# First attention: the query projection of 12 of 16 head pairs as Strassen block products, seven for eight

### Which function is being tuned?

```python
q = (latents @ Wq).reshape(b, q_len, N_KV_HEADS, N_GROUPS, HEAD_DIM)
k = (hidden_states @ Wk).reshape(b, kv_len, N_KV_HEADS, HEAD_DIM)
v = (hidden_states @ Wv).reshape(b, kv_len, N_KV_HEADS, HEAD_DIM)
scores = jnp.einsum('bqhgd,bkhd->bhgqk', q, k) * scale
attn = jax.nn.softmax(scores.astype(jnp.float32), axis=-1)
out = jnp.einsum('bhgqk,bkhd->bqhgd', attn, v)
return out.reshape(b, q_len, N_HEADS * HEAD_DIM) @ Wo
...
x = x + _L0_xattn_ref(_layernorm(x), ctx_4096, ...)
x = x + _L0_ffn_ref(_layernorm(x), ...)
x = x + _L1_xattn_ref(_layernorm(x), ctx_4096, ...)
x = x + _L1_ffn_ref(_layernorm(x), ...)
```

### What was edited?

From pair 4 on, the two heads' queries are one 2 x 2 block product: the weights in blocks of 256 input features (first or second half) by one head, the normed tokens in blocks of 256 features by 512 tokens. Seven block products (six matmuls of 512 columns each) replace eight. The four sums of token blocks are formed once, by DVE and ACT in steps 4 to 15, in buffers that are free by then: `T1` in place of a block of the normed tokens, `T2` in the context buffers, `T3` in `brow` and in the second output buffer, `T4` in a stage buffer. POOL forms four sums of weight blocks for each pair and splits seven factors of 256 columns. DVE forms the queries from the products with seven additions per pair, ACT copies the first product. The output of P x V has one buffer in place of two, and the Wo product of a step comes one step earlier. The bias rows and the router weights come into their buffers later. In the second attention one POOL operation on 511 columns has another form.

```diff
+        factor = wq.rearrange("p z j c -> p z (j c)").rearrange("p z (s c) -> p z s c", s=4)
+        wsum = [flat[:, CW * m:CW * m + CW] for m in range(4)]
+        u_sum = [kv_val[:, n, :] for n in range(2)]
+        c_sum = bb_bc[:]
+        t1_sum, t2_sum, t3_sum = token_sum[0], u_sum, c_sum
+        st_r = stage1.rearrange("p z r c -> p z (r c)").rearrange("p z (d t) -> p z d t", d=2)
+        first, second = slice(0, 512), slice(512, 1024)
+        T1 = [t_[:, 0:2, second] for t_ in (xnT_hi, xnT_lo)]
+        T2 = [t_[:].rearrange("p d t -> p (d t)").rearrange("p (d t) -> p d t", d=2) for t_ in (cT_hi, cT_lo)]
+        T3 = [brow[:], O[:, :, 1, :]]
+        T4 = [st_r[:, z] for z in range(2)]
+        BLOCKED = 4
+        def products(p, n):
+            return 4 * BLOCKED + 7 * (p - BLOCKED) + n
+        Q_DONE = products(PAIRS, 0)
...
             def load_wq(p, j):
-                wait(sp, a.wq_split[j], p)
+                if p <= BLOCKED:
+                    wait(sp, a.wq_split[j], p)
+                else:
+                    sp.wait_ge(a.factor, 7 * (p - 1 - BLOCKED) + (2, 5)[j])
...
+            sp.wait_ge(a.t_lo, 8)
+            sp.dma_start(rl_raw[:], rl).then_inc(rl_in, 16)
...
+                def split_factor(p, n, slot, src, free):
+                    m = 7 * (p - BLOCKED) + n
+                    pool.wait_ge(a.q, free)
+                    settled(pool)
+                    pool.tensor_scalar(factor[:, 0, slot, :], src, 1.0, 1.0, ALU.mult, ALU.mult).then_inc(a.factor_hi, 1)
+                    pool.wait_ge(a.factor_hi, m)
+                    pool.tensor_tensor(factor[:, 1, slot, :], src, factor[:, 0, slot, :],
+                                       ALU.subtract).then_inc(a.factor, 1)
+                def sum_weights(p):
+                    m = 4 * (p - BLOCKED)
+                    a11, a12, a21, a22 = [wq_raw[:, j, CW * d:CW * d + CW] for j in range(2) for d in range(2)]
+                    s1, s2, s3, s4 = wsum
+                    pool.wait_ge(a.wq_in[1], 16 * (p + 1))
+                    if isinstance(p, int) and p == BLOCKED:
+                        pool.wait_ge(a.wq_in[0], 16 * (p + 1))
+                    wait(pool, a.factor, 7 * (p - BLOCKED))
+                    pool.tensor_tensor(s1, a21, a22, ALU.add).then_inc(a.w_sum, 1)
+                    pool.tensor_tensor(s3, a11, a21, ALU.subtract).then_inc(a.w_sum, 1)
+                    pool.wait_ge(a.w_sum, m + 1)
+                    pool.tensor_tensor(s2, s1, a11, ALU.subtract).then_inc(a.w_sum, 1)
+                    pool.wait_ge(a.w_sum, m + 3)
+                    pool.tensor_tensor(s4, a12, s2, ALU.subtract).then_inc(a.w_sum, 1)
...
+                    if k % 4 == 2 and blocked and not (known and t + 2 >= STEPS):
+                        p = 2 * i + (k + 2) // 4
+                        pool.wait_ge(a.wq_in[0], 16 * (p + 1))
+                        split_factor(p, 1, 0, a11, products(p, -2))
+                    if k % 4 == 3 and blocked and not (known and t + 1 >= STEPS):
+                        p = 2 * i + (k + 1) // 4
+                        sum_weights(p)
+                        if known and t == 4 * BLOCKED - 1:
+                            split_factor(p, 1, 0, a11, 4 * BLOCKED - 1)
+                            split_factor(p, 2, 1, a12, 4 * BLOCKED - 1)
+                        else:
+                            split_factor(p, 2, 1, a12, products(p, -1))
+                            split_factor(p, 3, 2, wsum[1], products(p, 0))
+                    if k % 4 == 0 and blocked and not (known and t >= STEPS):
+                        p = 2 * i + k // 4
+                        if known and t == 4 * BLOCKED:
+                            split_factor(p, 3, 2, wsum[1], 4 * BLOCKED)
+                        split_factor(p, 4, 3, wsum[2], products(p, 0))
+                        split_factor(p, 5, 0, a22, products(p, 1))
+                    if k % 4 == 1 and blocked and not (known and t >= STEPS):
+                        p = 2 * i + k // 4
+                        split_factor(p, 6, 1, wsum[0], products(p, 2))
+                        split_factor(p, 7, 2, wsum[3], products(p, 3))
...
-                        pool.tensor_scalar(wq_raw[:, j, 1:D], wq_raw[:, j, 1:D], wq_raw[:, j, 0:1], 1.0, ALU.subtract,
-                                           ALU.mult).then_inc(a.wq_less, 1)
+                        pool.tensor_tensor(wq_raw[:, j, 1:D], wq_raw[:, j, 1:D], wq_raw[:, j, 0:1].to_broadcast([P, D - 1]),
+                                           ALU.subtract).then_inc(a.wq_less, 1)
...
+                    def query_hi(p_, n, j, half, src):
+                        act.wait_ge(a.block_sum, 7 * (p_ - BLOCKED) + (1, 4, 5, 7)[n])
+                        act.activation(Q[:, 0, j, 512 * half:512 * half + 512], src, ACT.Copy).then_inc(a.q_hi, 1)
                     for u in range(UNITS):
-                        if u == 3 and live(t):
+                        if blocked and k % 4 == 0 and u == 0:
+                            act.wait_ge(a.q, products(p, 1))
+                            act.wait_ge(a.q_lo, 4 * p)
+                            act.activation(u_sum[0], psQ[0][:], ACT.Copy).then_inc(a.p1, 1)
+                        if blocked and k % 4 == 0 and u == 2:
+                            query_hi(p, 0, 0, 0, c_sum)
+                        if blocked and k % 4 == 1 and u == 3:
+                            query_hi(p, 1, 1, 0, c_sum)
+                        if blocked and k % 4 == 2 and u == 2:
+                            query_hi(p, 2, 1, 1, u_sum[1])
+                        if blocked and k % 4 == 3 and u == 0:
+                            query_hi(p, 3, 0, 1, u_sum[0])
...
-                            wait(act, a.wo_sum, 2 * (s - 4))
-                            act.activation(O[:, 0, (k - 5) % 2, :], psO[:], ACT.Copy).then_inc(a.o_hi, 1)
+                            wait(act, a.wo_sum, 2 * (s - 3))
+                            act.activation(O[:, 0, 0, :], psO[:], ACT.Copy).then_inc(a.o_hi, 1)
...
+                act.wait_ge(a.q, 4 * BLOCKED)
+                for d in range(2):
+                    act.activation(T1[0][:, d], t1_sum[d], ACT.Copy).then_inc(a.t_hi, 1)
+                act.wait_ge(a.t_lo, 6)
...
+                    def query_lo(p_, n, j, half, src):
+                        dve.wait_ge(a.q_hi, 4 * p_ + n + 1)
+                        hi, lo = (Q[:, z, j, 512 * half:512 * half + 512] for z in range(2))
+                        dve.tensor_tensor(lo, src, hi, ALU.subtract).then_inc(a.q_lo, 1)
+                    def block_sums(u):
+                        if k % 4 == 0 and u == 1:
+                            dve.wait_ge(a.q, products(p, 2))
+                            dve.wait_ge(a.p1, p - BLOCKED + 1)
+                            dve.wait_ge(a.q_lo, 4 * p)
+                            dve.tensor_tensor(c_sum, psQ[1][:], u_sum[0], ALU.add).then_inc(a.block_sum, 1)
+                        if k % 4 == 0 and u == 3:
+                            query_lo(p, 0, 0, 0, c_sum)
+                            dve.wait_ge(a.q, products(p, 3))
+                            dve.wait_ge(a.block_sum, done + 1)
+                            dve.tensor_tensor(u_sum[0], psQ[0][:], u_sum[0], ALU.add).then_inc(a.block_sum, 1)
+                        if k % 4 == 1 and u == 1:
+                            dve.wait_ge(a.q, products(p, 4))
+                            dve.wait_ge(a.block_sum, done + 2)
+                            dve.tensor_tensor(u_sum[1], psQ[1][:], u_sum[0], ALU.add).then_inc(a.block_sum, 1)
+                        if k % 4 == 1 and u == 3:
+                            dve.wait_ge(a.q, products(p, 5))
+                            dve.wait_ge(a.block_sum, done + 3)
+                            dve.wait_ge(a.q_lo, 4 * p + 1)
+                            dve.tensor_tensor(c_sum, u_sum[1], psQ[0][:], ALU.subtract).then_inc(a.block_sum, 1)
+                        if k % 4 == 2 and u == 0:
+                            query_lo(p, 1, 1, 0, c_sum)
+                        if k % 4 == 2 and u == 1:
+                            dve.wait_ge(a.q, products(p, 6))
+                            dve.wait_ge(a.block_sum, done + 4)
+                            dve.tensor_tensor(u_sum[1], psQ[1][:], u_sum[1], ALU.add).then_inc(a.block_sum, 1)
+                            dve.tensor_tensor(u_sum[0], psQ[1][:], u_sum[0], ALU.add).then_inc(a.block_sum, 1)
+                        if k % 4 == 2 and u == 3:
+                            query_lo(p, 2, 1, 1, u_sum[1])
+                            dve.wait_ge(a.q, products(p, 7))
+                            dve.wait_ge(a.block_sum, done + 6)
+                            dve.tensor_tensor(u_sum[0], psQ[0][:], u_sum[0], ALU.add).then_inc(a.block_sum, 1)
+                        if k % 4 == 3 and u == 1:
+                            query_lo(p, 3, 0, 1, u_sum[0])
...
+                        if t in (4, 5):
+                            m = 3 * d
```

(135 more changed lines are left out.)

85 lines of the change are left out of this document (65 added, 20 removed).

### What did one profiled run look like?

How to read it: one execution, slowest core, us unless ns; L and a number is a source line. 1 busy time by engine, 2 the same in 40 slices (tenths; PEclk the granted TensorE clock), 3 DMA queues, 4 the chain that set the end, 5 groups by cost and what they waited for, 6 DMA issues and landing times. The chain is left out here.

```text
span 1375.8 us, 24766 instructions
## 1 busy us (share of the span) xinstructions
PE 1323.3 (96%) x7320; PEld 1152.4 (84%) x7320; DVE 912.9 (66%) x1914; ACT 728.8 (53%) x1975; POOL 668.1 (49%) x944
## 2 busy tenths in 40 slices
PE   7989999999999999999999797999999998899999
PEld 6889888888888888888888687899999976778887
DVE  6436666666666666666666766777777778676675
ACT  6556545544454544554445324777777764544531
POOL 2104555445545445544444126987777511555442
PEclk9999999999999999999999999999999999999999
DMA  6783101210102101121000102222222110121101
GB/s 229 242 254 126 32 24 39 66 41 30 30 32 71 46 19 30 47 74 32 15 15 0 62 16 81 82 82 81 80 80 89 41 47 31 54 69 47 46 31 62
DMA packets 73277, 88.60 MB, mean 64 GB/s; under 512 B 14210, under 2 KB 44930, under 8 KB 73092
## 3 DMA queue, kind: packets, MB, share of 16 engines
q1 hardware_dynamic: 73220, 87.91, 20.2%
HBM read 71.10 MB, written 16.78 MB: 64 GB/s over the span
## 5 line engine op out<-in xcount | busy, mean ns | idle before, releaser
L1668 PE MATMUL bank<-arena 128*128 128x512 f32 (+2 forms) x1024 | 371.9, 363 | 6.7 <-DMA arena<-vscr 2.6
L1670 PE MATMUL bank<-arena 128*128 128x512 f32 (+2 forms) x1024 | 366.5, 358 | 0.0
L1669 PE MATMUL bank<-arena 128*128 128x512 f32 (+2 forms) x1024 | 365.6, 357 | 0.0
L1307 DVE TENSOR_REDUCE negmax<-bank 128x1 f32<-128x320 f32 x256 | 125.7, 491 | 215.3 <-PE bank L1670 215.3
L949 ACT ACTIVATE arena<-bank 128x384 fp32r<-128x384 f32 x256 | 126.1, 493 | 239.3 <-PE bank L1772 239.0
L704 POOL TENSOR_SCALAR prob<-prob,rinv 128x64 f32<-128x64 f32 x256 | 82.2, 321 | 319.8 <-DVE rinv L1338 319.8
L1668 PEld LDWEIGHTS bank<-arena 128*128 128x128 f32 x1024 | 193.6, 189 | 43.9 <-issue 6.7
L1669 PEld LDWEIGHTS bank<-arena 128*128 128x128 f32 x1024 | 193.8, 189 | 34.9
L1670 PEld LDWEIGHTS bank<-arena 128*128 128x128 f32 x1024 | 193.5, 189 | 26.3
L1668 PE MATMUL bank<-xnT_hi,arena 128*128 128x512 f32 x392 | 165.8, 423 | 9.8 <-DVE arena L1520 3.5
L708 POOL TENSOR_SCALAR prob<-prob,rinv 128x320 f32<-128x320 f32 x256 | 137.2, 536 | 43.3 <-POOL prob L704 43.3
(11 more groups left out here) (195 smaller groups left out, 2668.9 us busy)
## 6 DMA issues: line engine op xcount, KB each, us to landing
wo_raw<-wo SPq DMA_DIRECT2D x24, 512.0 KB, 3.4
wq_wide<-wq1T SPq DMA_DIRECT2D x32, 256.5 KB, 2.7
wq_wide<-wq SPq DMA_DIRECT2D x32, 256.0 KB, 2.7
vscr<-arena SPq DMA_DIRECT2D x24, 256.0 KB, 3.3
arena<-kscr SPq DMA_DIRECT2D x24, 256.0 KB, 3.5
kscr<-arena SPq DMA_DIRECT2D x8, 512.0 KB, 3.3
arena<-vscr SPq DMA_DIRECT2D x16, 256.0 KB, 3.1
kv_val<-wo SPq DMA_DIRECT2D x8, 512.0 KB, 3.6
```

What stands on the lines that cost most here:

```text
L1307: dve.tensor_reduce(negmax[:, r, 0:1], psS[u % 2][:, 0:keys], AX, ALU.max, negate=True).then_inc(a.negmax, 1)
L1668: pe.matmul(dst, wT[0], mv_[0], start=first, stop=False)
L1669: pe.matmul(dst, wT[1], mv_[0], start=False, stop=False)
L1670: return pe.matmul(dst, wT[0], mv_[1], start=False, stop=last)
```

### How fast was the old version?

| | |
|---|---|
| median of 3 runs | 1377.94 us (1373.66 to 1381.32) |
| the profiled execution, its own time | 1377.58 us |
| span of its trace | 1375.8 us |
| PE busy over the span | 1323.3 us (96%), 7320 matmuls |
| DVE, ACT, POOL busy | 912.9, 728.8, 668.1 us (66%, 53%, 49%) |
| granted PE clock, mean | 0.993 of full speed |

### What was expected?

The prediction took the PE, busy 100% of the first attention, as the bound. Its terms summed as 1377.9 - 16.5 - 1 + 2.5 + 3 = 1366 us; it took 1365 us, range 1358 to 1374.

### Did it help?

The kernel now needs 1.1% more time.

| | before | after |
|---|---|---|
| median | 1377.98 us (1373.66 to 1381.32, 4 runs) | 1393.41 us (1392.29 to 1394.17, 4 runs) |
| ratio, 95% interval | | 1.0113 (1.0084 to 1.0142) |
| the profiled execution, its own time | 1377.58 us | 1393.32 us |
| span of its trace | 1375.8 us | 1391.2 us |
| PE matmuls | 7320 | 7248 |

A forecast was written before the change was run, and what follows sets the result against it.

The forecast's parts named there:

- 72 fewer matmuls at 0.23 us give 16.5 us.: On the PE, each of 12 pairs needs 42 query matmuls of 512 columns instead of 48, saving 16.5 us.
- POOL: about 7 us more per pair, ahead of the normalisations; the PE may wait some tenths of a microsecond in the short fourth step, 3 us over 12 pairs.: Four sums and seven splits on POOL; in each pair's last step 6.4 us precede the first normalisation, costing 3 us overall.
- DVE's seven sums are nearly hidden.: Seven DVE additions per pair, 1.2 us per step, nearly all hidden because DVE idles 3.7 us per step.
- The Wo product one step earlier shortens the drain, 1 us less.: At the drain, the earlier Wo product was estimated to save 1 us.
- A wait of 2.5 us ahead of step 16.: Once, the PE waits about 2.5 us for the last token sum, behind ACT and DVE work of step 15.
- The strongest way to the other side: POOL's queue late every pair; PE waits 2 us or more per pair, 1381 us; slower by over 0.5%: 0.07.

### Why was the prediction wrong?

The forecast was 1365 us, 13 us less than before; the kernel took 1393.4 us, 15.4 us more. The main cause is POOL's queue: the new weight sums and factor splits stand ahead of the normalisation of a step's first unit, and the PE waits for it in the third and fourth step of every pair. This costs 2.0 us per pair (42.76 us with POOL's new work, 40.72 us with it cut to 8 columns), which is more than the 1.38 us of matmuls saved. With the four weight sums alone cut to 8 columns the kernel took 1378.0 us, with the factor splits cut as well 1370.3 us; with no work taken away, but two of the seven splits put behind the first normalisation, 1375.7 us. The last of these shows that it is mainly the order of POOL's work and not its amount.

- *72 fewer matmuls at 0.23 us give 16.5 us.* Right in size: six matmuls of 0.23 us are gone from each pair, and with POOL's work cut a pair took 40.72 us against 41.71 us before, 0.4 us above what the matmul count alone gives. These 0.4 us are a wait in the shortened fourth step for the low part of the previous output, which the forecast did not have.
- *POOL: about 7 us more per pair, ahead of the normalisations; the PE may wait some tenths of a microsecond in the short fourth step, 3 us over 12 pairs.* This is the step that failed. The mechanism was named, and its size was too small by a factor of nearly eight: with POOL's new work cut the time fell by 23.1 us. The price of the operations was good (0.74 us a subtraction, and 5.3 us for the four sums and two splits against an estimated 6.4). What was missing is when they start. POOL takes them up behind the last normalisation of the previous step, and that one waits for a reciprocal which DVE forms only 3 us into the PE's step, so the new work starts 4.35 us into it. 4.35 + 5.3 + 1.0 us for the first normalisation are 10.7 us, and the PE's step was down to 9.05 us. The step before the change took 10.43 us; an estimate from these numbers is that even there the chain would have been 0.3 us too long, so most of the 1.38 us taken out of this step only made the wait longer.
- *The third step was left out of that sum.* Wo split and factor 1 take 4.7 us, and the PE waits 0.5 us for the normalisation behind them. A part of this was no queue but a conflict: the query blocks now lie in SBUF, so DVE's low-part subtraction has both inputs there, and it and POOL hold each other up. With one such subtraction per pair cut to 8 columns, the kernel took 1388.0 us, 5.4 us less. The same conflict touches the fourth step, where the last normalisation ahead of the four sums took 0.77 in place of 0.53 us. The Trainium skill, page "SBUF — State Buffer", section "Who interferes with whom", states it as a rule: a DVE instruction with two SBUF inputs contends with a GpSimd instruction that reads SBUF, through an exclusive lock, and the order of issue decides who blocks. The traces agree in both directions: POOL first, and DVE's 0.68 us became 1.14; DVE first, and POOL's 0.74 us became 1.25. Waiting for the other's end and then taking the plain time would make it 1.28 and 1.39 us, so both came out 0.14 us shorter than that.
- *DVE's seven sums are nearly hidden.* Borne out: with them cut to 8 columns the kernel took 1396.7 us, not less but 3 us more; by the timeline, DVE's low-part subtractions then met POOL's operations at other moments.
- *The Wo product one step earlier shortens the drain, 1 us less.* Wrong in sign. With that part alone the kernel before took 1381.4 us, 4.3 us more. In the traces its start is 2.8 us longer, and the stretch from step 65 to the feed-forward does not give this back but is another 2.8 us longer: the PE meets the layer norm's transposes 3.1 us before their input (0.8 us before the change), they stand ahead of the last Wo products, and the granted clock is 0.70 in the 10 us behind them against 1.00. The shares of the two in the longer drain were not separated.
- *A wait of 2.5 us ahead of step 16.* Too large: step 15 grew by 2.05 us, and 1.38 of it is the first product of pair 4, which now stands in this step, so the wait was at most 0.7 us.
- *The strongest way to the other side: POOL's queue runs late in every pair, the PE waits 2 us or more per pair, 1381 us; chance of slower by over 0.5% 0.07.* This is what happened, and the chance was too small. The time named for it does not follow from the forecast's own terms: 2 us in each of 12 pairs in place of the 3 us give 1377.9 - 16.5 - 1 + 2.5 + 24 = 1387 us. Most of the rest to 1393.4 us is the Wo part (4.3 us more where 1 us less was put).

The two parts cut one at a time gave 23.1 and 4.3 us. Without both the kernel would take 1366 us, an estimate from the two runs, since no run left out both. That this is the forecast is in part luck, as it holds 4 us of waits for the output's low part that the forecast did not have, and a second attention that is shorter than it reckoned with.

The span's difference adds up in the two traces, as differences of after less before: +3.2 us to step 6, +2.05 us in step 15, +11.8 us over 11 pairs from step 16 to step 60, -2.2 us from step 60 to step 65, +2.9 us from there to the first sum of the feed-forward, -2.4 us in all that follows; 15.4 us together. The last term lies where one POOL operation of the second attention became cheaper, but no run took that operation alone, so its cause stays open.

### What carries over to other kernels?

When an engine that is idle half the time gets more work, its busy share says little: draw the chain for the shortest step, from the last result that it must finish before the new work, through that work, to the first result that the bound engine waits for. Here the start of that chain (4.35 us into a step of 9.05 us) was missing from the sum. Work that is due late belongs behind the operation that others wait for; moving two splits by one place gave 17.7 us back with the same work done. And a step earlier in a pipeline need not shorten its drain: here the PE only came sooner to work whose input was not there, and the kernel took 4.3 us more.

### What did the runs show of the hardware?

A DVE subtraction of 512 columns took 0.68 us with one input in PSUM and the other in SBUF; with both in SBUF it took 0.68 us when it started ahead of POOL's operation and 1.14 us when it started 0.14 us behind POOL's subtraction. POOL's 256-column subtraction took 0.74 us in the second case and 1.25 us in the first, where it started 0.03 us behind DVE's. Moving a buffer from PSUM to SBUF was therefore not neutral for POOL.

A subtraction of one value per partition from 511 columns took POOL about twice as long as TENSOR_SCALAR (before) as it did as TENSOR_TENSOR with a broadcast operand (after). Both are groups by line and shape, 900 to 1000 us:

```profile
L745 POOL TENSOR_SCALAR wq_wide<-wq_wide 128x511 f32<-128x511 f32 x12 | 24.4, 2033 | 0.0
```

```profile
L834 POOL TENSOR_TENSOR wq_wide<-wq_wide 128x511 f32<-128x511 f32 x11 | 11.4, 1038 | 0.0
```
